# A recommender with attention over a history: where four engines do a group's side work

**Profile.** The page is one execution under the profiler, slowest core; times in us unless marked ns, Lnnn a source line. Parts: engine busy times, 40 slices in busy tenths (PEclk is TensorE's granted clock), DMA queues, the critical chain, the costliest instruction groups (busy, mean ns, idle before and its releaser), DMA issues.

```text
span 1055.8 us, 17052 instructions
## 1 busy us (share of the span) xinstructions
PE 753.4 (71%) x3417; PEld 422.5 (40%) x3418; DVE 674.5 (64%) x2067; ACT 406.2 (38%) x913; POOL 764.7 (72%) x810
## 2 busy tenths in 40 slices
PE   4367787868787887776676877677777674777665
PEld 2144343535343544443343434334344342434433
DVE  7767667676767676657475676757667474664543
ACT  6323544444443433333333444333434243333333
POOL 5756677777777777777777777777777777777770
PEclk9668997989797868888886898888889798877887
DMA  4116211111111111111111111111111111111121
GB/s 147 26 20 22 26 27 27 26 27 26 27 27 27 27 27 27 27 27 26 27 27 26 27 27 27 27 27 27 27 27 27 26 27 27 27 26 27 27 25 3
DMA packets 42615, 30.37 MB, mean 29 GB/s; under 512 B 28704, under 2 KB 28848, under 8 KB 42608
## 3 DMA queue, kind: packets, MB, share of 16 engines
q0 software_dynamic: 25728, 26.40, 15.5%
q1 hardware_dynamic: 16880, 3.90, 1.7%
HBM read 29.79 MB, written 0.01 MB: 28 GB/s over the span
## 4 chain that ended last, share of the span: by engine, by line
POOL 36%; issue 19%; PE 4%; POOLq 3%; DMA 1%; ACT 1%; DVE 1%; ACTq 0%; DVEq 0%; SPq 0%
POOL hist_in L439 36%; POOLq L454 2%; DMA hist_in<-in_table,idx 1%; PE psL L677 1%; PE psL L682 1%; PE psT L665 1%; PE psL L755 1%; ACT hist_pe L510 0%; POOLq L459 0%; PE psS L784 0%; POOLq L452 0%; ACT rows_x L516 0%; PE psX L672 0%; POOLq L456 0%; DMA idx<-rows_all 0%
## 5 line engine op out<-in xcount | busy, mean ns | idle before, releaser
L439 POOL DMA_INDIRECT hist_in<-in_table,idx x804 | 763.4, 950 | 263.9 <-issue 242.0
L677 PE MATMUL psL<-itemT,aw 128*128 (+1 forms) x216 | 150.8, 789 | 9.6 <-ACT itemT L521 9.6
L665 PE MATMUL psT<-cst,hist_pe 128*128 128x128 f32 x432 | 82.6, 322 | 88.9 <-ACT hist_pe L510 88.7
L978 DVE TENSOR_TENSOR pT<-psT,itemT 128x512 f32<-128x512 f32 x108 | 74.7, 692 | 109.2 <-ACT hT L571 78.7
L682 PE MATMUL psL<-hT,aw 128*128 128x512 f32 x216 | 142.9, 749 | 0.0
L992 DVE TENSOR_REDUCE rows_x<-prod 128x585 f32 (+1 forms) x108 | 129.5, 1199 | 17.0 <-DVE prod L987 14.7
L755 PE MATMUL psL<-pT,aw 128*128 128x512 f32 x214 | 129.1, 689 | 7.8 <-DVE pT L978 5.5
L763 PE MATMUL psL<-h,aw 128*64 128x256 f32 x428 | 74.5, 429 | 75.7 <-ACT h L556 75.5
L556 ACT ACTIVATE h<-psL,aw 128x512 f32<-128x512 f32 x107 | 73.5, 687 | 140.8 <-PE psL L755 140.3
L987 DVE TENSOR_TENSOR prod<-rows_x,psS 128x585 f32<-128x585 f32 x108 | 82.8, 766 | 65.7 <-ACT psS L549 36.7
L549 ACT ACTIVATE psS<-score,neg_max 128x9 f32<-128x9 f32 x107 | 29.1, 272 | 201.8 <-DVE neg_max L1109 201.8
(11 more groups left out here) (210 smaller groups left out, 1042.7 us busy)
## 6 DMA issues: line engine op xcount, KB each, us to landing
hist_in<-in_table,idx POOLq DMA_INDIRECT x804, 2.4
idx<-rows_all SPq DMA_DIRECT2D x108, 4.0 KB
hist_nat<-in_history SPq DMA_DIRECT2D x3, 500.0 KB, 6.0
mw<-in_mlp SPq DMA_DIRECT2D x1, 658.5 KB, 7.4
aw<-in_attention SPq DMA_DIRECT2D x1, 420.5 KB, 7.4
cst<-in_consts SPq DMA_DIRECT2D x1, 348.5 KB, 3.1
side_nat<-in_side SPq DMA_DIRECT2D x1, 272.0 KB, 6.7
first<-in_first SPq DMA_DIRECT2D x1, 132.0 KB, 2.3
```

Of the source, the lines that this page charges most:

```text
L439: pool.indirect_dma_start(out=hist_in[:, p, j, :], out_offset=None, in_=a["table"], in_offset=bass.IndirectOffsetOnAxis(ap=idx[p][:, j:j + ...
L665: ins = pe.transpose(psT[:, q * P:(q + 1) * P], hist_pe[:, q * P:(q + 1) * P], ident)
L677: pe.matmul(psL1[:, :].rearrange("p (q n) -> p q n", q=PAIRS), w_item, item, start=True, stop=False)
L978: dve.tensor_tensor(pT[:, :].rearrange("p (q n) -> p q n", q=PAIRS), psT[:, :].rearrange("p (q n) -> p q n", q=PAIRS), item, ALU.mult).the ...
```

**Timings so far.**

| | before |
|---|---|
| median of 3 runs | 1055.49 us (1054.89 to 1055.7) |
| the profiled execution's time | 1057.73 us |
| its span in the trace | 1055.8 us |
| mean granted TensorE clock | 0.841 |
| GpSimd busy | 764.7 us (72%) |
| TensorE busy | 753.4 us (71%) |
| VectorE busy | 674.5 us (64%) |
| ScalarE busy | 406.2 us (38%) |

**Reference program.**

```python
u_emb = user_W[user_id]; i_emb = item_W[item_id]
c_emb = cat_W[item_category]; d_emb = dur_W[item_dur_bkt]
hist = hist_W[history_seq]
feat = jnp.concatenate([hist, tb, hist * t, hist - t], axis=-1)   # t, tb: the item's row
h = jax.nn.relu(feat @ aW0 + ab0)          # 256 -> 64
h = jax.nn.relu(h @ aW1 + ab1)             # 64 -> 32
scores = (h @ aW2 + ab2)[..., 0]
scores = jnp.where(history_seq == 0, -1e9, scores)
w = jax.nn.softmax(scores, axis=-1)
pooled = jnp.einsum('bl,bld->bd', w, hist)
x = jnp.concatenate([u_emb, i_emb, c_emb, d_emb, user_dense, item_dense, pooled], axis=-1)
h = jax.nn.relu(x @ mW0 + mb0)             # 244 -> 256
h = jax.nn.relu(h @ mW1 + mb1)             # 256 -> 128
return jax.nn.sigmoid((h @ mW2 + mb2)[..., 0])
```

**Patch.**

1. The row 0..127 that the selection compares with (`count_ps`) moves from PSUM bank psM0 to psM1 and is written at the start; TensorE's wait for the selection matrix moves from chunk 0's first extra product to the permutation and to `layer1`, and the wait for `m0_ready` before the selection goes.
2. The rank lookup was one product over 15 x 203 values and one reduction; it becomes 15 instructions that compare, multiply and accumulate.
3. The category lookup and the sorting back of logits move from chunk 2 to a chunk 3 of its own kind, so a group has at least 6 chunks; VectorE adds the logits before it builds the next selection matrix, not after.
4. At a group's end VectorE makes the sum and the division before the product for the next group, and in the last group the next group's work is left out on three engines.

A few waits that followed from the order of one engine's instructions go as well.

```diff
-MIN_CHUNKS = DEPTH + 1
+MIN_CHUNKS = DEPTH + 2
...
-        count_ps = psM0[:, 2 * P:3 * P]
+        count_ps = psM1[:, 2 * P:3 * P]
...
@@ scalar
             act.wait_ge(consts_loaded, 16)
+            act.activation(count_ps, iota, ACT.Copy).then_inc(counted, 1)
             act.wait_ge(first_loaded, 16)
...
             act.wait_ge(bias_done, 1)
-            act.activation(count_ps, iota, ACT.Copy)
...
                 act.activation(h1[:, :], psL1[:, :], ACT.Relu, bias=b0).then_inc(h1_ready, 1)
+                if kind == 3:
+                    act.wait_ge(cd_done, g + 1)
+                    act.activation(cd_T[:, :], psX[0:3 * CD, 2 * P:3 * P], ACT.Copy).then_inc(cd_ready, 1)
...
                 if last:
                     weigh(t)
-                    keep_item(g + 1)
-                    copy_rows(at, other)
+                    with act.If(g < G - 1):
+                        keep_item(g + 1)
+                        copy_rows(at, other)
...
-                    act.wait_ge(cd_done, g + 1)
-                    act.activation(cd_T[:, :], psX[0:3 * CD, 2 * P:3 * P], ACT.Copy).then_inc(cd_ready, 1)
...
+                chunk(g, act.snap(before + 3), 3)
                 last_chunk = load_last(act, g)
-                with act.Fori(3, last_chunk) as c:
-                    chunk(g, act.snap(before + c), 3)
-                chunk(g, act.snap(before + last_chunk), 4, last=True)
+                with act.Fori(4, last_chunk) as c:
+                    chunk(g, act.snap(before + c), 4)
+                chunk(g, act.snap(before + last_chunk), 5, last=True)
...
@@ tensor (its loop over the chunks changes as ScalarE's does)
             pe.wait_ge(chunks_ready, 1)
+            pe.wait_ge(counted, 1)
...
             def permute(g):
+                pe.wait_ge(pick_ready, g + 1)
                 pe.wait_ge(moved_ready, g + 1)
...
             def layer1(slot):
+                pe.wait_ge(pick_ready, slot + 1)
...
                 if kind == 0:
-                    pe.wait_ge(pick_ready, g + 1)
                     pe.matmul(psM0[:, 0:P], w_last[:, :], itemT[0:D, bass.ds(g * P, P)], start=True, stop=True
                               ).then_inc(last_l1, 1)
+                if kind == 3:
+                    look_up(g)
+                    to_natural(g)
                 pe.wait_ge(h1_ready, t + 1)
...
                 if last:
-                    turn_item(g + 1)
-                    pe.wait_ge(item_kept, g + 2)
-                    add_item(g + 1)
-                add_hist(t + 1)
+                    with pe.If(g < G - 1):
+                        turn_item(g + 1)
+                        pe.wait_ge(item_kept, g + 2)
+                        add_item(g + 1)
+                        add_hist(t + 1)
+                else:
+                    add_hist(t + 1)
...
                 if kind == 2:
                     layer1(g)
                     logit(g)
-                    look_up(g)
-                    to_natural(g)
...
-            pe.wait_ge(pick_ready, G + 1)
             layer0_ids()
...
@@ vector
             dve.wait_ge(ranked_done, 1)
-            chain(dve.tensor_tensor(
-                found[:, :, :], same[:, :, :],
-                psV[:, 0:W + 1].rearrange("p (o c) -> p o c", o=1).broadcast_to([P, G1, W + 1]), ALU.mult))
-            chain(dve.tensor_reduce(rank0[:, :], found[:, :, :], AX.X, ALU.add))
+            for g in range(G1):
+                ins = dve.scalar_tensor_tensor(out=found[:, g, :], in0=levels, scalar=level[:, g + 1:g + 2],
+                                               in1=psV[:, 0:W + 1], op0=ALU.is_equal, op1=ALU.mult,
+                                               accum_out=rank0[:, g:g + 1])
+            chain(ins)
...
-            dve.wait_ge(bias_read, 1)
+            dve.wait_ge(counted, 1)
             pick_group()
...
                 dve.wait_ge(rank_step, g + 1)
-                dve.wait_ge(m0_ready, g * 2 + 2)
+                gather_logits(g)
                 pick_group()
-                gather_logits(g)
...
                 extract(g + 1, dve.compute_val(dve.snap((t5 + 1) % DEPTH)))
-                dve.wait_ge(item_kept, g + 2)
-                times_item(g + 1, t5 + 1)
+                next_half = dve.compute_val(dve.snap(next_before % 2))
+                sum_before(next_before, next_half, last_half)
+                finish(g + 1, sum_of(next_half), next_before)
+                with dve.If(g < G - 1):
+                    dve.wait_ge(item_kept, g + 2)
+                    times_item(g + 1, t5 + 1)
                 with dve.If(last_chunk < next_chunks):
                     sort_step(next_before + last_chunk)
...
-                next_half = dve.compute_val(dve.snap(next_before % 2))
-                sum_before(next_before, next_half, dve.compute_val(dve.snap((next_before + 1) % 2)))
-                finish(g + 1, sum_of(next_half), next_before)
```

More of the change, by code:

```diff
@@ L289, in build @@
         tab_rested = sem("tab_rested")
+        counted = sem("counted")
         pick_ready = sem("pick_ready")
@@ L818, in _ @@
                 chunk(g, pe.snap(before + 2), 2)
+                chunk(g, pe.snap(before + 3), 3)
                 last_chunk = load_last(pe, g)
-                with pe.Fori(3, last_chunk) as c:
-                    chunk(g, pe.snap(before + c), 3)
-                chunk(g, pe.snap(before + last_chunk), 4, last=True)
-            pe.wait_ge(pick_ready, G + 1)
+                with pe.Fori(4, last_chunk) as c:
+                    chunk(g, pe.snap(before + c), 4)
+                chunk(g, pe.snap(before + last_chunk), 5, last=True)
             layer0_ids()
@@ L887, in prepare @@
                                          in1=pad_row[:, :], op0=ALU.add, op1=ALU.add).then_inc(prep_step, 1)
-                dve.wait_ge(prep_step, n0 + 4)
             def count_last(g, n0):
@@ L914, in _ @@
             prepare(0, z_0[:, :], 0.0, 0)
+            dve.wait_ge(prep_step, 4)
             dve.tensor_scalar(key_row[:, :], key[:, 0:L], LAST_KEY, None, ALU.is_le).then_inc(prep_step, 1)
@@ L1135, in masks @@
                 dve.tensor_scalar(keep[:, :], pen[:, :], 0.0, None, ALU.is_equal).then_inc(start_step, 1)
-            START = 5
+            START = 4
             def start_score(g):
@@ L1152, in start_score @@
                                   ).then_inc(soft_step, 1)
-                dve.sem_inc(start_step, 1)
             def find_ids(g):
@@ L1178, in _ @@
                 last_chunk = load_last(dve, g)
-                acc = sum_of(dve.compute_val(dve.snap(before % 2)))
+                even = dve.compute_val(dve.snap(before % 2))
+                odd = dve.compute_val(dve.snap((before + 1) % 2))
+                acc = sum_of(even)
                 masks(g, before, next_before)
@@ L1189, in _ @@
                 t = dve.snap(before + 1)
-                half = dve.compute_val(dve.snap(t % 2))
-                go_on(t, half, dve.compute_val(dve.snap((t + 1) % 2)))
+                go_on(t, odd, even)
                 times_item(g, t + 1)
@@ L1213, in _ @@
                 t2 = dve.snap(before + 2)
-                half2 = dve.compute_val(dve.snap(t2 % 2))
-                go_on(t2, half2, dve.compute_val(dve.snap((t2 + 1) % 2)))
+                go_on(t2, dve.compute_val(dve.snap(t2 % 2)), odd)
                 with dve.If(g < G - 1):
@@ L1240, in _ @@
                 t5 = dve.snap(before + last_chunk)
-                half5 = dve.compute_val(dve.snap(t5 % 2))
-                go_on(t5, half5, dve.compute_val(dve.snap((t5 + 1) % 2)))
+                last_half = dve.compute_val(dve.snap(t5 % 2))
+                go_on(t5, last_half, dve.compute_val(dve.snap((t5 + 1) % 2)))
                 softmax(t5, last_chunk)
```

**Predicted.** The prediction took GpSimd's gathers to bound the kernel, leaving its pauses and the tail to gain: 1055.5 - 9.8 (last pause) - 2.3 (tail) = 1043.4 us, 8 times in 10 between 1040 and 1048.5 us.

**Effect.** New time over old: 0.9929, so faster.

In four timed runs of each the change takes the kernel from 1055.60 us (1054.89 to 1055.85) to 1048.09 us (1046.77 to 1049.05); the ratio is 0.9929 with a 95% interval of 0.9912 to 0.9946. That is 7.5 us, where 12.1 us were forecast; 1048.09 us lies inside the stated range, near its upper end (1048.5). The two spans differ by more, 1055.8 - 1047.1 = 8.7 us, since the profiled execution of before (1057.73 us) was 2.1 us above the median and that of after (1049.05 us) 1.0 us.

The account below looks back on a forecast made before the run.

Parts of the forecast that it names:

- GpSimd bounds the kernel and later groups are worth nothing: Whole kernel: 804 gathers at 1.25 us make about 1005 of 1056 us; work moved inside later groups gains nothing by itself.
- Chunk 0 runs while VectorE ranks: First group: fifteen fused lookups take 5 us, the matrix is ready at 60.1, and the permutation starts 9.7 us earlier.
- Chunks 1 and 2 follow by the same amount: First group, behind the permutation: chunks 1 and 2 also come 9.7 us earlier.
- The moved lookup, less VectorE's new order, is worth 0 to 0.5 us: Chunk 3: TensorE gains about 3 us, VectorE starts its sum some 2 us later; together 0 to 0.5 us.
- The tail is worth 2.3 us: After the last gather: sum, reciprocal and scaling end near 1046.5, so TensorE transposes then, not at 1048.90; 2.3 us gained.
- the first term: First group: GpSimd's last pause ends near 98 us instead of 107.79, 9.8 us earlier, and GpSimd stays saturated after that.
- the second: Tail of the kernel: the last transpose comes earlier, worth 2.3 us.
- The strongest way to the slower side: All 16 groups: VectorE's wait for logits, about 2.3 us each, makes buffers late; 1080 us, given little; slower overall 0.03.

**Why the prediction was right on the cause and too large in the sum.**

**The main cause.** The 7.5 us (1055.60 to 1048.09, ratio 0.9929) come for about half to two thirds from one moved wait: TensorE no longer stands in chunk 0 of the first group for the selection matrix, but only ahead of the permutation that uses it. With that wait moved alone in the kernel before, GpSimd's last pause ends at 99.12 us instead of 107.79, and the time falls by 4.9 us (ratio 0.9954); with that wait alone put back in the changed kernel, the pause ends at 105.65 us and only 3.8 us of the gain are left (ratio 0.9964). The new end of the last group gives 0.8 us more by the traces of before and after; with it put back alone the kernel was at a ratio of 0.9937, 0.8 to 1.8 us above the changed kernel's two results of 0.9929 and 0.9920, which the intervals (about 0.0017 either way) do not resolve. The rest, 1.8 to 3.0 us, was not assigned to a part of the change. By the one set of ratios the wait is worth 0.0046 of the time alone and 0.0035 in the presence of the rest, 3.7 to 4.9 us; by the pauses, 5.7 to 8.7 us. The two need not agree: between the last pause and the last gather the same 737 gathers take 920.4 to 922.6 us in different executions, the execution traced with the wait moved alone was 2.0 us faster than that kernel's median, and its old tail took 1.4 us longer than in before. So no finer share is claimed.

**GpSimd bounds the kernel and later groups are worth nothing: right.** Between its last pause and its last gather GpSimd takes 920.4 us before and 920.7 us after, at 1.25 us a gather and without a pause. The category lookup, the order at a group's end and VectorE's longer way to the selection matrix all changed in between, fifteen times, and none of it shows as a late buffer in any of the eight traces.

**Chunk 0 runs while VectorE ranks: right.** The extra product ran at 45.55 us instead of 61.86, and the permutation started at 60.50 instead of 69.83, 9.3 us earlier where 9.7 were forecast. The fifteen fused lookups took 5.3 us, forecast 5.0, against 6.7 us for the product and the reduction. One of these lookups starts every 0.35 us, 0.13 us above the 0.22 us that 203 values took in the 3045-wide product (3.33 us); the spacing also holds the read of the accumulator (0.08 us).

**"Chunks 1 and 2 follow by the same amount": the step that failed.** The forecast passed the whole lead of the permutation on to the chunks behind it. But the permutation itself took 6.3 us instead of the 4.4 us of before, so chunk 1's first product behind it gained only 74.07 - 66.65 = 7.4 us; in the changed kernel's second trace, where the permutation took 5.55 us, it gained 74.07 - 65.84 = 8.2 us. The cause is the clock. Before, TensorE had worked for 8 us at 0.50 ahead of the permutation, and the clock rose to 1.00 about 1.8 us into it (mean 0.79); now it stands idle for 5.66 us, waiting for the matrix, and runs nearly all of it at 0.50 (mean 0.52). When useless products filled that idle time, the clock stayed at 1.00, the permutation took 3.55 us, and with the same done in the tail and in chunk 3 the kernel was at a ratio of 0.9894 (0.9878 to 0.9911), by the ratios 2.7 us to 3.7 us below the changed kernel's two results of 0.9920 and 0.9929 (its interval overlaps with that of the 0.9920, 0.9903 to 0.9937, and lies just below that of the 0.9929). How much of that belongs to the permutation no run separates; GpSimd's last pause ended at 97.26 us there, 1.1 and 2.7 us earlier than in the changed kernel's two traces. The forecast took the length of the work from the rows of before, without asking what clock it had there and what it would have at its new place.

**The moved lookup, less VectorE's new order, is worth 0 to 0.5 us: right.** TensorE's first product of chunk 3 came 94.11 - 83.29 = 10.8 us earlier, but GpSimd's last pause only 7.8 us. From chunk 1 to chunk 3 the lead had grown by 3.4 us, and 3.0 of them were given back: VectorE waited for the logits and built the selection matrix ahead of the sum of chunk 3, TensorE waited 2.24 us for that sum, and the work behind it ran at a granted clock of 0.50. Before, it was chunk 3 that ran at 0.51, and chunk 4 had 0.96 (102 to 107 us). How much of the 3.0 us is the wait and how much the clock no run separates. With the lookup put back the kernel took 1048.88 us, beside 1049.60 us for the changed kernel on the same chip, intervals overlapping.

**The tail is worth 2.3 us: right up to the transpose, wrong for the end.** Counted from the last chunk's copy the transpose came 2.4 us earlier (7.03 instead of 9.47 us). But TensorE had been idle for 3.88 us ahead of it, and from the transpose to the last activation it took 6.26 us at a clock of 0.50, where before the same work took 4.62 us at 1.00. Left over are 0.8 us. With products in that idle time the same stretch took 4.69 us at 1.00, and from the last chunk's copy to the last activation it was 11.76 us instead of 13.29: the 1.5 us by which this term fell short.

**The sum.** 9.8 + 2.3 = 12.1 us were forecast. The traces show 7.8 + 0.8 us, and 0.7 us by a chunk ahead of the tail that ran faster in this one execution, less 0.4 us by which the last gather landed later and 0.2 us in between: 8.7 us; the medians say 7.5. By these traces the first term was 2.0 us too large and the second 1.5 us, for the same reason: the work moved forward, but it now stands right behind idle time of TensorE and runs at 0.52 and 0.50. The second is the firmer: the tail takes the same 13.29 us in both traces of the changed kernel, while GpSimd's last pause ended at 98.36 us in the second, 9.4 us earlier than before and near the 9.8 forecast, without a better time (ratio 0.9920). That the total still fell inside the range owes something to the range's width of 8.5 us; the clock was no part of the reasoning behind it.

**The strongest way to the slower side did not come.** It was late buffers in every group, by VectorE's wait for the logits ahead of the selection matrix. That wait is there (0.81 us in the first group), but after the first group no buffer came late: the 920.7 us above hold no pause.

**The counting row's other bank** gave no time of its own that a run isolates. In every run with the wait moved, the row lies in psM1; whether it had to leave psM0 for that was not shown.

**What stays open.** Whether chunks 3 and 4 of the first group can be kept at a clock of 1.00, and what that is worth: the nine products put there ran at a mean of 0.70 themselves and cost 2.1 us. The effect of the fused ranking by itself was not run; with the wait alone the permutation started 1.25 us later than in the changed kernel and yet ended within 0.1 us of it (66.89 against 66.80, at a mean clock of 0.66 against 0.52), so in those two traces it brought nothing.

**What to carry to other kernels.**

When one engine is saturated for nine tenths of a kernel, look only at its pauses and at what stands before its first and after its last piece of work; here one wait, which stood on the path in one group of sixteen, was worth 3.7 to 4.9 us, while the changes to every group were worth nothing that could be measured. A wait put in front of a whole chunk, when only the last product of it needs the result, is worth moving; here the row that the selection compares with was moved to another bank along with it, and no run moved the wait without that. When a wait is shortened on TensorE, forecast the work behind it at the clock that it may have after its new idle time, not at the clock of the old rows: here the permutation, 5.66 us of idle time ahead of it, took 6.30 us at 0.52 and not 4.40 at 0.79, and the end of the tail, behind 3.88 us, took 6.26 us at 0.50 and not 4.62 at 1.00.

**What the runs showed of the hardware.**

- A permutation of 45 products took 3.55 us at a granted clock of 1.00, 4.40 us at 0.79 and 6.30 us at 0.52; two traces of the same kernel had 6.30 us at 0.52 and 5.55 us at 0.61, so the moment at which the clock rises is not fixed by the program alone.
- The clock also fell behind a shorter wait: in the changed kernel's first trace TensorE was busy 4.60 of the 7.40 us from 83.0 to 90.4 us, with one wait of 2.24 us at the end, and the next 9.8 us ran at 0.50, though it was busy in 8.99 of them. In its second trace the same wait of 2.24 us ended at 89.62 us, and the clock was 1.00 up to about 92.1.
- A lookup of 203 values with comparison, product and accumulation, one operand in PSUM, took VectorE 0.35 us from one to the next, its accumulator's read of 0.08 us included.
- 737 gathers of one row per partition, mostly 0.94 to 0.95 us each with 0.30 us between them, took 920.4 to 922.6 us in eight executions without a pause: 1.2506 to 1.2535 us each.
